# Mixture of experts behind Mamba and attention: when slots are padded, when the first experts are chosen, and where scatters are issued

## Chip, cores and metric

One core of one Trainium2 chip. The metric is the device time of one execution, in microseconds (us). A profile is one execution of its own.

## What is computed

One decoder layer in float32 on x of shape [2, 1024, 256], 2048 tokens. Three sublayers each take a LayerNorm of x and are added to it; the first holds a residual block of its own (Mamba, then an MLP).

```python
x = x + L0_attn(layernorm(x))        # Mamba-2 (8 heads, state 64), then an MLP of width 1024
x = x + L0_xattn(layernorm(x), ctx)  # 16 heads over 154 context rows, masked
h = layernorm(x)                     # mixture of experts: 12 experts, 3 per token
topw, sel = top_k(h @ Wg, 3); topw = softmax(topw)
cw = einsum('bsk,bske->bse', topw, one_hot(sel, 12))
u = gelu(einsum('bsd,edh->ebsh', h, Wup) + bup)             # 256 -> 1024
x = x + einsum('bse,ebsd->bsd', cw, einsum('ebsh,ehd->ebsd', u, Wdown) + bdown)
```

## The kernel before

It is written by engine, each with its own program; every order between engines is a semaphore. The 2048 tokens are 16 tiles of 128 rows (`NT`), in four groups of four (`NG`, `TG`). Mamba runs group by group to about 330 us, the MLP to about 475, then attention group by group to 717 us, then the experts.

**Attention with gating.** In `att_group(g, following, gated)` each engine has 16 steps `u` per group (GpSimd's run from 4 to 20). Between the steps of group g stands the gating of the group before, `gated` = g - 1: VectorE normalises its rows (`gate_rows`, into `rowx`), picks three experts per token, and `gate_slots` gives each token its place in each expert's region of a DRAM tensor `slots` and adds to `run`, the rows that each expert has so far. From step 13 GpSimd writes the rows to `slots`, 12 scatters a group (`scatter`, L1337, one indirect DMA of 128 rows of 269 floats each: the normalised row, the token's number, its 12 weights). `scattered` ends the group with a wait until all have landed; `gate_rows` of the next waits for that. The gating of the last group runs inside the first expert pass.

**Slots.** Each of the 12 experts has `ROWS` = 2304 rows of `slots`; one more tile behind them holds pad rows alone. A tile that is only partly filled must hold pad rows behind its last token: a pad row has the number of a spare row of `out`. `pad_experts` writes two tiles of pad rows behind each expert's count (L269), when the counts of all four groups are known: twelve DMAs, six issued by SyncE and six by ScalarE.

**First expert pass.** `early_table` (VectorE, L844 to L874, at step 9 of group 3) takes the counts of the groups gated so far (three), picks the four experts with the most rows (`NV`), two full tiles of 128 of each (`VT`), and so 8 early tiles (`KA`); a tile that isn't full is replaced by the tile of pad rows. SyncE then loads the first two experts (`load_early`: 2.1 MB each; two buffers), waits for the scatters of three groups, and reads tile 0 (`read_early`, L331).

**One tile of the expert stage.** The rows are read to `xt`, turned by TensorE (`turn_tile`, L1687), copied by VectorE (`take_rows`, L815), multiplied up (L1697), Gelu on ScalarE (L1226), down (L1708), and `give_rows` on VectorE (L832 to L835) adds the bias and multiplies by the token's weight into `ysc`. GpSimd's `add_rows` (L1373) adds the 128 rows to `out` by an indirect DMA. There is one `ysc`: `give_rows` of the next tile waits for `y_gone`, which `add_rows` gives when the accumulate has landed; TensorE's down of the tile after that waits for `y_ready`; and SyncE reads the tile after next only when `give_rows` is done (`meta_ready`). After the 8 early tiles a loop over the experts runs their other tiles, at least two each, loading the next expert beside them.

The order on the two queues that the change touches, in the first pass:

```python
# SyncE                                      # GpSimd
load_early(0); load_early(1)                 add_rows(0); add_rows(1)
wait rows_out (3 groups); read_early(0)      wait pos_ready; scatter 6
wait c_out of group 3; copy it to out        add_rows(2)
read_early(1), (2), (3); load_early(2)       scatter 6
pads; read_early(4); pads; read_early(5)     add_rows(3) ... add_rows(7)
```

## Time and profile before

| | |
|---|---|
| median of three runs | 1183.1 us (1182.35 to 1183.68) |
| the profiled execution, its own time | 1187.98 us |
| its span, first to last instruction | 1186.2 us |
| TensorE matmul busy | 1002.1 us (84%) |
| VectorE, ScalarE, GpSimd busy | 538.3, 431.0, 333.7 us |
| DMA | 73.94 MB, 62 GB/s over the span |
| accumulates into `out` | 55 |
| scatters into `slots` | 48 |
| run-time pads | 6 by SyncE, 6 by ScalarE, 269.0 KB each |

Engines are PE (TensorE matmul), PEld (its weight loads), DVE (VectorE), ACT (ScalarE), POOL (GpSimd) and SP (SyncE). L1373 is line 1373 of the kernel. A busy TensorE is not one at its peak. PEclk is the granted clock as a share of 2.4 GHz; 0.50 is the lower level, 1.2 GHz. In the rows below, "[7.57 <-DMA scr<-slots]" is idle time of that engine before the instruction and what ended it; several tiles that share one buffer are named `scr` or `ps`.

### The profile page before, as it was taken

How to read it: one execution, taken by the hardware profiler on the slowest of the kernel's cores; microseconds unless marked ns; L12 is line 12 of the kernel's file. 1: busy time of each engine (PE TensorE's matmuls, PEld its weight loads, DVE VectorE, ACT ScalarE, POOL GpSimd, SP SyncE). 2: the span in 40 equal slices, each digit the busy share in tenths (PEclk: the TensorE clock that was granted, in tenths of full speed). 3: DMA queues.
4: the chain of work that ended last, by engine and by line, in shares of the span. 5: the costliest groups of instructions: out<-in, count | busy, mean ns of one | idle time of the engine just before them, and what ended most of it. 6: DMA issues, size and time to landing. Idle time of an engine off the chain costs nothing.

```text
span 1186.2 us, 18832 instructions
## 1 busy us (share of the span) xinstructions
PE 1002.1 (84%) x5692; PEld 777.2 (66%) x5693; DVE 538.3 (45%) x1290; ACT 431.0 (36%) x892; POOL 333.7 (28%) x272
## 2 busy tenths in 40 slices
PE   0897888878859999697879776869999999899995
PEld 0455454453546666576667565768888889798995
DVE  6765767657762332767786672511111111111111
ACT  1432524326312322454444333323333333333331
POOL 0150431413400100543656542332122112111221
PEclk9988998889989999898999988979999999999998
DMA  9100000000000000000111133666444444644221
GB/s 324 31 1 0 0 0 0 0 0 0 0 0 1 0 1 0 1 1 19 42 33 39 46 135 105 179 181 185 108 114 112 107 112 112 182 111 107 41 39 24
DMA packets 58153, 73.94 MB, mean 62 GB/s; under 512 B 7040, under 2 KB 51584, under 8 KB 58112
## 3 DMA queue, kind: packets, MB, share of 16 engines
q1 hardware_dynamic: 46256, 57.95, 15.6%
q0 software_dynamic: 10224, 13.83, 6.8%
q10 hardware_dynamic: 1632, 1.65, 0.5%
q8 instruction: 21, 0.34, 0.1%
q14 instruction: 20, 0.16, 0.0%
HBM read 53.92 MB, written 19.49 MB: 62 GB/s over the span
## 4 chain that ended last, share of the span: by engine, by line
PE 50%; DVE 19%; DMA 13%; issue 10%; POOL 4%; ACT 2%; DVEq 1%; POOLq 0%; SPq 0%; ACTq 0%
PE ps L1708 10%; DMA out_x<-scr 10%; PE ps L1697 9%; PE ps L1549 5%; PE ps L1557 5%; DVE reg L478 5%; PE ps L1656 3%; DVE scr L786 2%; PE ps L1505 2%; DMA scr<-slots 2%; PE ps L1490 2%; POOL slots L1337 2%; PE ps L1646 1%; PE ps L1423 1%; PE ps L1635 1%
## 5 line engine op out<-in xcount | busy, mean ns | idle before, releaser
L1226 ACT ACTIVATE reg<-ps,bup 128x128 f32<-128x128 f32 x440 | 161.8, 368 | 270.7 <-PE ps L1697 241.2
L1708 PE MATMUL ps<-r,reg 128*128 128x256 f32 x880 | 213.1, 386 | 11.9 <-DVE scr L835 11.7
L1697 PEld LDWEIGHTS ps<-scr,r 128*128 128x128 f32 x1760 | 207.6, 194 | 6.4 <-issue 3.1
L1697 PE MATMUL ps<-scr,r 128*128 128x128 f32 x1760 | 209.0, 277 | 1.7 <-issue 1.4
L1373 POOL DMA_INDIRECT out_x<-scr x55 | 85.7, 1558 | 342.7 <-DVE scr L835 236.5
L1708 PEld LDWEIGHTS ps<-r,reg 128*128 128x128 f32 x880 | 161.1, 193 | 31.5 <-DVE scr L835 13.4
L815 DVE COPY scr<-ps 128x256 f32<-128x256 f32 x56 | 23.8, 424 | 209.4 <-PE ps L1687 209.4
L1328 POOL TENSOR_TENSOR scr<-scr,smx 128x616 f32<-128x616 f32 x64 | 79.0, 1234 | 110.7 <-DVE smx L791 110.4
L1656 PE MATMUL ps<-reg,scr 128*128 128x128 f32 x640 | 86.5, 286 | 13.3 <-DVE scr L799 13.2
L1656 PEld LDWEIGHTS ps<-reg,scr 128*128 128x128 f32 x640 | 81.1, 202 | 17.2 <-issue 13.0
L832 DVE TENSOR_TENSOR scr<-ps,bdn 128x256 f32<-128x256 f32 x55 | 23.4, 425 | 128.7 <-POOLq L1377 88.7
L1183 ACT ACTIVATE scr<-ps 128x640 f32<-128x640 f32 x64 | 45.0, 703 | 84.4 <-PE ps L1646 84.4
L478 DVE SCALAR_TENSOR_TENSOR reg<-reg,colv 128x512 f32<-128x512 f32 (+1 forms) x72 | 63.8, 922 | 7.7 <-ACT reg L1049 6.6
L1549 PE MATMUL ps<-nT,r 128*128 128x512 f32 x128 | 57.9, 612 | 11.1 <-DVE rowv L674 11.1
L1282 POOL TENSOR_TENSOR scr<-consts,s_a 128x1024 f32<-128x1024 f32 x16 | 34.1, 2143 | 117.1 <-DVE s_a L514 117.1
L786 DVE TENSOR_TENSOR scr<-ps,mk 128x616 f32<-128x616 f32 x64 | 50.7, 792 | 21.3 <-PE ps L1635 12.0
L1557 PE MATMUL ps<-r,reg 128*128 128x256 f32 x256 | 56.7, 379 | 0.0
L1128 ACT ACTIVATE reg<-ps,colv 128x512 f32<-128x512 f32 x32 | 22.0, 687 | 91.8 <-PE ps L1549 91.8
L791 DVE TENSOR_REDUCE smx<-scr 128x4 f32<-128x616 f32 x64 | 50.9, 795 | 9.7 <-DVE scr L786 0.7
L1337 POOL DMA_INDIRECT slots<-scr x48 | 47.5, 989 | 25.7 <-DMA out_x<-scr 13.8
L1646 PE MATMUL ps<-consts,scr 128*128 128x128 f32 x320 | 50.6, 292 | 4.4 <-ACT scr L1183 4.4
L1557 PEld LDWEIGHTS ps<-r,reg 128*128 128x128 f32 x256 | 48.2, 190 | 8.1 <-issue 1.9
(248 smaller groups left out, 1361.4 us busy)
## 6 DMA issues: line engine op xcount, KB each, us to landing
r<-in_Wup SPq DMA_DIRECT2D x16, 1024.0 KB, 5.8
r<-in_Wdown SPq DMA_DIRECT2D x16, 1024.0 KB, 8.4
scr<-slots SPq DMA_DIRECT2D x56, 134.5 KB, 2.1
X<-in_x SPq DMA_DIRECT2D x4, 512.0 KB, 6.3
out_x<-X SPq DMA_DIRECT2D x4, 512.0 KB, 3.0
bdn<-in_bdown SPq DMA_DIRECT2D x16, 128.0 KB, 8.2
slots<-scr SPq DMA_DIRECT2D x6, 269.0 KB, 7.8
slots<-scr ACTq DMA_DIRECT2D x6, 269.0 KB, 7.5
```

What stands on the lines that cost most here:

```text
L478: ins = STT(xbc[0:pp, k, :], pre[0:pp, k, w:w + GW], tap(k, w), xbc[0:pp, k, :], ALU.mult, ALU.add)
L786: TT(sc[s][:, :, 0:S2], ps[:, 2 + 2 * half:4 + 2 * half, :].rearrange("p c (h n) -> p (c h) n", h=2)[:, :, 0:S2], mk[:, :].unsqueeze(1).to ...
L1226: A(eT[:, m, :], bank(2 + m % 4, TW), ACT.Gelu, bias=bup[s][:, m:m + 1]).then_inc(S["d_gel"], 1)
L1328: TT(sc[s][:, :, 0:S2], sc[s][:, :, 0:S2], over(smx[s][:, :], S2), ALU.subtract).then_inc(S["c_sub"], 1)
L1337: pool.indirect_dma_start(slots, bass.IndirectOffsetOnAxis(ap=posk[:, 3 * j + r:3 * j + r + 1], axis=0), rowx[:, j, :], None).then_inc(row ...
L1373: pool.indirect_dma_start(t["out"], bass.IndirectOffsetOnAxis(ap=ytok[:, r:r + 1], axis=0), ysc[:, r, :], None, compute_op=ALU.add).then_i ...
L1549: ins = mm(bank(2 + m % 4), wfc[:, k, m * P:(m + 1) * P], nT[:, k, :], start=(k == 0), stop=(k == KB - 1))
L1557: ins = mm(ps[:, 6 + j % 2, 0:D], gT[:, m, j * P:(j + 1) * P], wproj[:, m, :], start=(m == 0), stop=(m == FB - 1))
L1646: ins = pe.transpose(ps[:, 6 + kc // 4, (kc % 4) * P:(kc % 4 + 1) * P], pr[s][:, kc, :], ident)
L1656: ins = mm(ps[:, 1, q * P:(q + 1) * P], pT[s][:, kc, :], vone[:, g // GPB, kc, q, :, :].rearrange("p h n -> p (h n)"), start=(kc == 0), st ...
L1697: ins = mm(bank(2 + m % 4, TW), wup[s][:, c, m * P:(m + 1) * P], xT[:, c, :], start=(c == 0), stop=(c == KB - 1))
L1708: ins = mm(ps[:, 6 + r, 0:D], eT[:, m, r * P:(r + 1) * P], wdn[s][:, m, :], start=(m == 0), stop=(m == HB - 1))
```

## The change

`slots` is filled whole with pad rows as soon as the initial loads are issued: twelve DMAs of 2304 rows by SyncE, one for the spare tile, one for the spare rows of `out`. `padrow` moves out of the shared scratch, and VectorE makes it at the start. GpSimd waits for the fill once, ahead of attention's steps. `pad_experts`, its waits and `tabc` go.

`early_table` runs in group 2 (`EG` = 2), in three parts at steps 9, 11 and 13, behind the score work of each step; it sees the counts of groups 0 and 1. SyncE's loads of the first two experts, its wait for the scatters and read 0 move forward with it; the copy of group 2 to `out` comes behind read 0, and read 1 ahead of the wait for the last group.

`add_rows` is cut in two: `give` issues the accumulate, `landed` waits for it. In the first pass four of the last group's scatters are issued between the two, after gives 1, 2 and 3.

```diff
@@ -53,6 +53,7 @@
     KA = NV * VT
+    EG = 2
     EPS = 1e-5
...
@@ -222,14 +221,16 @@
         ytok = cut(SUB).bitcast(U32)
+        assert at[0] >= SPAN
+        padrow = cut(RW)
         eT = gT[:, :, 0:TW]


         x_in = [sem(f"x_in{g}") for g in range(NG)]
         prm_in, mlp_in, att_in = (sem(n) for n in ("prm_in", "mlp_in", "att_in"))
         exp_in = [sem(f"exp_in{s}") for s in range(2)]
-        acc_in, late_in, rows_out, pad_out, spare_out, xt_in, acc_out = (
-            sem(n) for n in ("acc_in", "late_in", "rows_out", "pad_out", "spare_out", "xt_in", "acc_out"))
+        acc_in, late_in, rows_out, pad_out, xt_in, acc_out = (
+            sem(n) for n in ("acc_in", "late_in", "rows_out", "pad_out", "xt_in", "acc_out"))
         dve_step = sem("dve_step")
...
@@ -260,14 +261,6 @@
                     yield b, gi, eng.snap(b * GPB + gi)
-
-        def pad_experts(eng, first, last):
-
-            eng.wait_ge(S["cnt_ready"], 1 + 1)
-            for e in range(first, last):
-                used = eng.value_load(tabc[0:1, e:e + 1], min_val=0, max_val=NTOK)
-                eng.dma_start(slots[ds(used + e * ROWS, 2 * TW), :].rearrange("(r p) n -> p r n", p=P),
-                              padrow.unsqueeze(1).to_broadcast([P, 2 * SUB, RW])).then_inc(pad_out, 16)

@@ -310,12 +303,17 @@

+            sp.wait_ge(S["pad_ready"], 1 + 1)
+            for e in range(E):
+                sp.dma_start(slots[e * ROWS:(e + 1) * ROWS, :].rearrange("(r p) n -> p r n", p=P),
+                             padrow.unsqueeze(1).to_broadcast([P, ROWS // P, RW])).then_inc(pad_out, 16)
+            sp.dma_start(slots[E * ROWS:E * ROWS + TW, :], padrow).then_inc(pad_out, 16)
+            sp.dma_start(t["out"][NTOK:NTOK + P, :], padrow[:, 0:D]).then_inc(acc_in, 16)
+
             acc = t["out"].rearrange("(t p) d -> p t d", p=P)
-            with sp.Fori(0, NG - 1) as g:
+            with sp.Fori(0, EG) as g:
                 sp.wait_ge(S["c_out"], TG * g + TG + 1)
                 sp.dma_start(acc[:, ds(TG * g, TG), :], X[:, ds(TG * g, TG), :]).then_inc(acc_in, 16)
-            sp.dma_start(t["out"][NTOK:NTOK + P, :], padrow[:, 0:D]).then_inc(acc_in, 16)
-            sp.dma_start(slots[E * ROWS:E * ROWS + TW, :], padrow).then_inc(spare_out, 16)

@@ -338,18 +336,19 @@
             load_early(1)
-            sp.wait_ge(rows_out, (NG - 1) * TG * 3 * 16)
-            sp.wait_ge(spare_out, 16)
+            sp.wait_ge(rows_out, EG * TG * 3 * 16)
             read_early(0)
+            for g in range(EG, NG - 1):
+                sp.wait_ge(S["c_out"], TG * g + TG + 1)
+                sp.dma_start(acc[:, TG * g:TG * g + TG, :], X[:, TG * g:TG * g + TG, :]).then_inc(late_in, 16)
+            read_early(1)
             sp.wait_ge(S["c_out"], NT + 1)
             sp.dma_start(acc[:, NT - TG:NT, :], X[:, NT - TG:NT, :]).then_inc(late_in, 16)
-            for k in range(1, 4):
-                read_early(k)
+            read_early(2)
+            read_early(3)
             sp.wait_ge(S["dn_ps"], 2 * SUB + 1)
             load_early(2)
-            pad_experts(sp, 0, 3)
             read_early(4)
-            pad_experts(sp, 3, 6)
             read_early(5)
@@ -361,7 +360,6 @@
             sp.wait_ge(rows_out, NT * 3 * 16)
-            sp.wait_ge(pad_out, E * 16)

@@ -439,6 +437,9 @@
             dve.wait_ge(prm_in, 8 * 16)
+            c(dve.memset(padrow, 0.0))
+            f()
+            dve.tensor_copy(padrow[:, D:D + 1], tokid[:, NT:NT + 1]).then_inc(S["pad_ready"], 1)
             TS(aneg[:, :], rowv[:, RO["alog"]:RO["alog"] + NH], 80.0, None, ALU.min).then_inc(S["aneg_in"], 1)
@@ -688,9 +689,6 @@

-            c(dve.memset(padrow, 0.0))
-            f()
-            c(dve.tensor_copy(padrow[:, D:D + 1], tokid[:, NT:NT + 1]))
             c(dve.tensor_copy(run, rowv[:, RO["tstart"]:RO["tstart"] + E]))
@@ -837,47 +835,49 @@

-            def early_table():
...
-                dve.tensor_copy(atab[:, NV:NV + KA], arow.rearrange("p v j -> p (v j)")).then_inc(S["early_ready"], 1)
+            def early_table(part):
+
+                f()
...
+                    c(dve.max(atop, akey))
...
+                elif part == 1:
+                    c(dve.max_index(aix, atop, akey))
...
+                else:
+                    c(TT(aoh, aoh, anum.unsqueeze(1).to_broadcast([P, E, NV]), ALU.mult))
...
+                    dve.tensor_copy(atab[:, NV:NV + KA], arow.rearrange("p v j -> p (v j)")).then_inc(S["early_ready"], 1)
...

             def att_group(g, following, gated):

                 for u in range(16):
-                    if u == 9 and following is None:
-                        early_table()
                     if u % 4 == 1 and u > 4:
@@ -891,6 +891,8 @@
                         att_scores(following, u - 12)
+                    if g == EG and u in (9, 11, 13):
+                        early_table((u - 9) // 2)
                     if following is not None and u in (1, 2):
@@ -936,7 +938,6 @@
                 f()
-                dve.tensor_copy(tabc, cnt).then_inc(S["cnt_ready"], 1)
                 c(TT(cnt, cnt, aused, ALU.subtract))
@@ -1248,8 +1249,6 @@
                 early_hidden(k)
-                if k < 6:
-                    pad_experts(act, 2 * k, 2 * k + 2)
             act.wait_ge(S["tab_ready"], 1 + 1)
@@ -1361,33 +1360,38 @@
                 att_shift(0, u)
+            pool.wait_ge(pad_out, 16 * (E + 1))
             att_group(0, 1, None)
             for g in range(1, NG - 1):
                 att_group(g, g + 1, g - 1)
             att_group(NG - 1, None, NG - 2)

-            def add_rows(k):
+            def give(k):
                 for r in range(SUB):
                     pool.wait_ge(S["y_ready"], 2 * (SUB * k + r + 1) + 1)
                     pool.sem_inc(pool_pad, 1)
                     pool.indirect_dma_start(t["out"], bass.IndirectOffsetOnAxis(ap=ytok[:, r:r + 1], axis=0),
                                             ysc[:, r, :], None, compute_op=ALU.add).then_inc(acc_out, 16)

-                    pool.wait_ge(acc_out, 16 * (SUB * k + r + 1))
-                    pool.sem_inc(S["y_gone"], 1)
-
-            pool.wait_ge(acc_in, 16 * NG)
-            add_rows(0)
-            add_rows(1)
-            pool.wait_ge(S["pos_ready"], NG + 1)
-            for n in range(6):
-                scatter(n // 3, n % 3)
-            add_rows(2)
-            for n in range(6, 3 * TG):
-                scatter(n // 3, n % 3)
-            for k in range(3, KA):
-                add_rows(k)
-            pool.wait_ge(late_in, 16)
+            def landed(k):
+                pool.wait_ge(acc_out, 16 * SUB * (k + 1))
+                pool.sem_inc(S["y_gone"], SUB)
+
+            def add_rows(k):
+                give(k)
+                landed(k)
+
+
+            pool.wait_ge(acc_in, 16 * (EG + 1))
+            for k in range(KA):
+                give(k)
+                if k == 1:
+                    pool.wait_ge(S["pos_ready"], NG + 1)
+                if 1 <= k < 4:
+                    for n in range(TG * (k - 1), TG * k):
+                        scatter(n // 3, n % 3)
+                landed(k)
+            pool.wait_ge(late_in, 16 * (NG - EG))
             pool.wait_ge(S["tab_ready"], 1 + 1)
```

## Rows read from the trace of the kernel before

**Rows 1.** By stage: stretch, length, busy us (instructions) each, PEclk, DMA share, GB/s
```profile
35.00:475.00 440.00, 386.18 (x1442) 233.66 (x1442) 247.93 (x486) 153.88 (x262) 107.30 (x80) 0.94 0.00 0
653.00:717.00 64.00, 48.45 (x359) 41.07 (x357) 41.45 (x113) 23.64 (x41) 32.09 (x31) 0.89 0.31 109
717.00:818.00 101.00, 74.99 (x460) 67.29 (x461) 27.71 (x110) 33.28 (x79) 26.03 (x23) 0.86 0.54 147
...
725.00:730.00 5.00, 4.91 (x21) 4.41 (x20) 0.46 (x2) 3.14 (x6) 0.00 (x0) 0.52 0.00 0
...
818.00:1186.00 368.00, 343.91 (x2332) 316.04 (x2330) 67.48 (x235) 136.91 (x373) 73.75 (x48) 0.99 0.42 102
```

**Rows 2.** TensorE in order of time: start, duration, line, [idle before]
```profile
698.65 2.48 PE L1656 MATMUL ps<-reg,scr 128*128 128x128 f32 x10 [5.04 <-DVE scr L799]
...
709.78 1.35 PE L1656 MATMUL ps<-reg,scr 128*128 128x128 f32 x10 [0.46 <-DVE scr L799]
...
714.26 2.40 PE L1656 MATMUL ps<-reg,scr 128*128 128x128 f32 x20
724.23 0.69 PE L1687 MATMUL ps<-consts,scr 128*128 128x128 f32 x2 [7.57 <-DMA scr<-slots]
...
725.43 3.78 PE L1697 MATMUL ps<-scr,r 128*128 128x128 f32 x16
...
730.27 1.95 PE L1697 MATMUL ps<-scr,r 128*128 128x128 f32 x16
...
735.21 0.41 PE L1687 MATMUL ps<-consts,scr 128*128 128x128 f32 x2 [1.26 <-issue]
```

**Rows 3.** VectorE in order of time, first and last operation of early_table
```profile
693.69 0.16 DVE L844 TENSOR_TENSOR scr<-scr,rowv 128x12 f32<-128x12 f32 x1
...
697.67 0.17 DVE L874 CAST scr<-scr 128x8 int32<-128x8 f32 x1
```

**Rows 4.** SyncE's DMA issues in order of time, second early read
```profile
732.68 18.77 SPq L331 DMA_DIRECT2D scr<-slots  x3
```

**Rows 5.** Chain of waits, 690 to 870 us: start, duration, what
```profile
718.64 2.52 DMA slots<-scr
...
751.39 7.57 DMA out_x<-scr
...
767.87 7.83 DMA out_x<-scr
...
784.13 8.27 DMA out_x<-scr
```

**Rows 6.** GpSimd in order of time, first expert pass
```profile
759.78 0.99 POOL L1337 DMA_INDIRECT slots<-scr  x1 [6.81 <-DMA out_x<-scr]
...
794.35 1.58 POOL L1373 DMA_INDIRECT out_x<-scr  x1 [8.60 <-DVE scr L835]
801.71 1.57 POOL L1373 DMA_INDIRECT out_x<-scr  x1 [5.77 <-DVE scr L835]
```

**Rows 7.** GpSimd in order of time, attention groups 0 and 2
```profile
489.51 1.21 POOL L1328 TENSOR_TENSOR scr<-scr,smx 128x616 f32<-128x616 f32 x1 [3.78 <-DVE smx L791]
...
656.17 0.97 POOL L1337 DMA_INDIRECT slots<-scr  x1 [0.30 <-issue]
```

**Rows 8.** Line L1373 (accumulates), 700 to 870 us: issue to landing
```profile
DMA to landing us min/median/max: 3.7/3.9/9.3
```

**Rows 9.** ScalarE's DMA queue, 690 to 820 us: packets, MB, share of 16 engines
```profile
q10 hardware_dynamic: 1632, 1.65, 4.2%
```

**Rows 10.** Line L269 (run-time pads), whole kernel: issue to landing
```profile
DMA to landing us min/median/max: 3.7/7.8/11.1
```

**Rows 11.** ScalarE in order of time, start of the kernel
```profile
26.61 1.28 ACT L1023 ACT_TABLE_LOAD   x1
```

**Rows 12.** VectorE in order of time, groups 2 and 3
```profile
635.40 0.80 DVE L786 TENSOR_TENSOR scr<-ps,mk 128x616 f32<-128x616 f32 x1 [0.83 <-PE ps L1635]
...
661.51 0.16 DVE L703 COPY scr<-tokid 128x4 f32<-128x4 f32 x1
```

More of the change, by code:

```diff
@@ L153, in build @@
         ygat = [cut(DI) for _ in range(2)]
-        at[0] = 0
+        SPAN, at[0] = at[0], 0
         qT = cut(KB * GW).rearrange("p (k n) -> p k n", k=KB)
@@ L179, in build @@
         rowx = cut(TG * RW).rearrange("p (j n) -> p j n", j=TG)
-        padrow = cut(RW)
         lg = cut(TG * E).rearrange("p (j n) -> p j n", j=TG)
@@ L201, in build @@
         tab = cut(2 * E + 1).bitcast(I32)
-        tabc = cut(E).bitcast(I32)
         tilef = cut(MT)
@@ L239, in build @@
                      "k_flat v_flat kv_ready c_var c_n c_sc cx_ready c_out c_max "
-                     "d_var d_n d_lg d_shift sel_ready pos_taken pos_ready cw_ready cnt_ready early_ready tab_ready xT_ready meta_ready y_sum y_ready aneg_in").split()
+                     "d_var d_n d_lg d_shift sel_ready pos_taken pos_ready cw_ready pad_ready early_ready tab_ready xT_ready meta_ready y_sum y_ready aneg_in").split()
         pe_names = ("nT_ps dt_ps x_ps z_ps c_ps xT_ps bg_ps seg_ps off_ps st_ps y_ps yT_ps op_ps "
@@ new lines, in early_table @@
+            def early_table(part):
+                f()
+                if part == 0:
+                    tstart = rowv[:, RO["tstart"]:RO["tstart"] + E]
+                    f()
+                    c(TT(acnt, run, tstart, ALU.subtract))
+                    f()
+                    c(STT(akey, acnt, 16.0, iota12[:, :], ALU.mult, ALU.add))
+                    f()
+                    c(dve.max(atop, akey))
+                    f()
+                elif part == 1:
+                    c(dve.max_index(aix, atop, akey))
+                    c(TS(ahas[:, :, 0], atop[:, 0:NV], 16.0 * TW, None, ALU.is_ge))
+                    c(TS(ahas[:, :, 1], atop[:, 0:NV], 32.0 * TW, None, ALU.is_ge))
+                    f()
+                    c(dve.tensor_copy(aixf, aix))
+                    c(TT(anum, ahas[:, :, 0], ahas[:, :, 1], ALU.add))
+                    f()
+                    c(TT(aoh, over(iota12[:, :], NV), aixf[:, 0:NV].unsqueeze(1).to_broadcast([P, E, NV]), ALU.is_equal))
+                    c(TS(anum, anum, float(TW), None, ALU.mult))
+                    for j in range(VT):
+                        c(TS(arow[:, :, j], aixf[:, 0:NV], float(ROWS), float(j * TW - E * ROWS), ALU.mult, ALU.add))
+                    f()
+                else:
+                    c(TT(aoh, aoh, anum.unsqueeze(1).to_broadcast([P, E, NV]), ALU.mult))
+                    c(TT(arow, arow, ahas, ALU.mult))
+                    c(dve.tensor_copy(atab[:, 0:NV], aixf[:, 0:NV]))
+                    f()
+                    c(dve.tensor_reduce(aused, aoh, AX, ALU.add))
+                    c(TS(arow, arow, float(E * ROWS), None, ALU.add))
+                    f()
+                    c(TT(astep[:, 1:E], aused[:, 1:E], aused[:, 0:E - 1], ALU.subtract))
+                    c(dve.tensor_copy(astep[:, 0:1], aused[:, 0:1]))
+                    f()
+                    c(TS(astep[:, 1:E], astep[:, 1:E], float(ROWS), None, ALU.add))
+                    f()
+                    dve.tensor_copy(atab[:, NV:NV + KA], arow.rearrange("p v j -> p (v j)")).then_inc(S["early_ready"], 1)
```

31 lines of the change are left out of this document (removed).

## The prediction, on record before the changed kernel ran

> **What bounds the kernel now.** I read the busy time by stage first [rows 1]. From 35 to 475 us (Mamba, then the MLP) the DMA engines are idle to two places. From 818 us on TensorE is busy 343.91 of 368 us: that is the main expert loop, 47 tiles (55 accumulates in the page, less the 8 early ones), so 343.91 / 47 = 7.3 us of matmul per tile, and little is left to win. Between them stand the last attention group (653 to 717 us) and the first expert pass (717 to 818 us, 101 us for 8 tiles, which would be 59 us at 7.3), both with TensorE at three quarters and at a granted clock of 0.89 and 0.86 on the mean. The change works in these two stages, so I looked at them line by line: first TensorE's order of time with what ended each idle stretch [rows 2], then the engines that it waits for.
>
> Three things end last there. (a) In the last attention group TensorE stands 5.04 us before L1656 at 698.65 and then runs it in 2.48 us, where the same ten matmuls after a short wait take 1.35 [rows 2]; VectorE is then in `early_table`, from 693.69 to 697.84 [rows 3]. (b) Attention's matmuls end at 714.26 + 2.40 = 716.66; the first tile is turned only at 724.23, after 7.57 us of waiting for its rows, the next 16 records of L1697 take 3.78 us instead of 1.95 (the granted clock of 725 to 730 us is 0.52, near the lower of its two levels, 1.2 GHz [rows 1]), and the second tile costs 1.26 us more [rows 2], since its read is issued only at 732.68, behind the wait for the end of attention [rows 4]. (c) In the pass itself the chain of waits goes through the accumulates into `out`: 7.57, 7.83 and 8.27 us from issue to landing [rows 5], and between the first two and their successors stand six scatters each, which GpSimd starts only after the landing (the first at 759.78 stands for both [rows 6]).
>
> **The change part by part.** I keep the clock of the trace of before and hold the end of attention at 716.66 first; its shift is added after.
>
> *First pass chosen a group earlier, its end (b).* The expert choice now rests on groups 0 and 1, so the first tile's rows are scattered by group 2's end and read during group 3. The 7.57 us go to zero, with the slow clock behind them (3.78 - 1.95 = 1.83). The second read stands ahead of the wait for `c_out` of the last group, so the 1.26 us go too: 7.57 + 1.83 + 1.26 = **10.7 us**. What is late next there is VectorE's copy of the turned tile, some tenths that TensorE fills with attention's last output. Gives 0 and 1 move by 10.7: give 1 from 751.39 to 740.7.
>
> *Scatters under the landing (c).* After give 1 there are 4 scatters instead of 6, issued before the wait. One takes 0.97 + 0.30 us [rows 7], so four take 5.1 and, with give's own 1.6 us, end before give 1 lands at 740.7 + 7.57 = 748.3. From a landing to the next give VectorE and GpSimd need 794.35 - (784.13 + 8.27) = 1.95 us [rows 5, 6]. Give 2 comes at 748.3 + 1.95 = 750.2; before, 767.87. Its landing isn't in the trace as it will be: it can't be seen before 1.6 + 5.1 = 6.7 us, the issue of its own give and scatters, and the longest seen is 9.3 [rows 8]; two of the landings with an expert's weights beside them were 7.6 and 8.3. I take 6.9, near the floor, because load 2 should be nearly through by then and the pads are gone. Give 3: 750.2 + 6.9 + 1.95 = 759.1 (784.13 before). Load 3 lies beside it, so 8.27 stays: give 4 at 759.1 + 8.27 + 1.95 = 769.3 (794.35). Give 5 follows at the old distance of 7.36: 776.7, before 801.71 [rows 6]. **25.0 us** in all for the pass, the 10.7 among them. From there the steps repeat as before, so the shift reaches the end.
>
> A rule speaks for the longer end of that landing. On the row, an accumulate takes 3.9 us in the middle and up to 9.3 [rows 8]. The Trainium skill, DMA: Bandwidth & Descriptors, section "Queues, rings and completion order", says that a completion's semaphore write is strongly ordered: it lands only after every earlier write of that DMA engine, on whichever queue. By it give 2 also waits for the four scatters ahead of it and what is left of load 2, and its landing would be some 7.8 us rather than 6.9; the sum would be one microsecond smaller.
>
> *Pads.* Twelve run-time pads (6 on SP's queue ahead of tile reads 4 and 5, 6 on ScalarE's between tiles) leave the pass, 1.65 MB of them on ScalarE's queue [rows 9]. They are part of what made landing 2 and read 4 late; I count nothing beyond the landings above. In their place SP issues 12 fills of 2304 rows of 1076 bytes, 29.7 MB, after the initial loads, at about 31 us. The packets of ScalarE's pads took 4.2% of 16 engines over 130 us for 1632: 53 ns each, so 27,648 take 92 us [rows 9], in a stretch where the DMA share is 0.00 [rows 1]. GpSimd waits for it ahead of the fifth shift of attention, at 489.51 [rows 7]: 458 us of room. Were each 269 KB of it to take the shortest landing of a pad, 3.7 us [rows 10], one after the other, nine per expert for twelve experts, it would be 400 us: still covered. So 0. Behind SP's wait for `pad_ready` stand only attention's output copies. The two VectorE operations that make `padrow` sit ahead of a step that waits for a table load of ScalarE ending at 27.89 [rows 11]; some half a microsecond, covered; without that cover it is lost once.
>
> *Early table moved (a).* Group 3 loses its 4.15 us and the slow matmuls behind them, 2.48 - 1.35: 5.3, of which I take **5.0**, as GpSimd's shifts between scatters become late next. Group 2 gets the table in three parts, in places where VectorE idles 0.83 us (before L786 at 635.40) and more [rows 12]: I add **0.7**; the bounds are 0 and the whole 4.15.
>
> *Weights and scatters in group 2.* The table is now done at about 650 us, so two experts' weights are loaded from then on, against the last scatters of group 1, the last of which is issued at 656.17 [rows 7]. With no weights beside it such a scatter is through 2.52 us after its issue at 718.64 [rows 5]; VectorE asks for it in `gate_rows` at 661.51 [rows 12], and GpSimd's `scattered` stands ahead of group 3's shifts. Under load an accumulate gains 7.57 - 3.9 = 3.7 us, so the scatter would be through at 656.17 + 2.5 + 3.7 = 662.4: I add **1.0**; the bounds are 0 and, with 9.3 us, 4.
>
> Also moved: group 2's copy to `out` behind read 0, and `late_in` counts two: neither is waited for before tile 8. The choice itself: I ran the reference's router on its inputs. After two groups the four most used experts have 528, 509, 297 and 283 rows, after three 787, 676, 411 and 394: the same four (two change places), all with two full tiles, so 55 tiles as before.
>
> Sum: 25.0 + 5.0 - 0.7 - 1.0 = **28.3 us**. The profiled execution took 1187.98 us, 1.8 over its span and 4.9 over the median of 1183.1. It becomes 1159.7, the median **1154.8**.
>
> **Rivals.** *The scatters lengthen the landing that should hide them.* GpSimd writes their rows while the accumulate reads and writes its own; if landings 2, 3 and 4 end only after the fourth scatter has landed, each takes 6.7 + 2.5 = 9.2 to 6.7 + 7.6 = 14.3 us. At 11.5 that is 4.6 + 3.2 + 3.2 = 11 us less: 1166. Against it: six scatters ahead of landings 2 and 3 left them within 0.7 us of landing 1 [rows 5].
> *Group 2 pays for the early loads:* bound 4 instead of 1, plus a slow clock of one: 1159; inside the range.
> *Slower: the fill isn't done in time.* Place: GpSimd's wait ahead of 489.51. Below 29.7 MB / 458 us = 65 GB/s every further microsecond delays attention; below 61 GB/s (28.3 us late) the kernel is slower than before; at 55 GB/s it gives 540 - 458 = 82 us, 1237. Against it: 53 ns a packet, and the bound of 400 us.
> *It doesn't do what it says:* fewer than 8 full early tiles would cost 7.3 us each; the counts exclude it but for rounding.
>
> **How the numbers follow.** Forecast 0.70; long landings 0.15; group 2 pays 0.06; fill late 0.04; something that I don't see in Mamba or the start, about no change 0.03 and slower 0.02. Range: shorter by no table cost (0.7), no collision (1.0), shorter landings 3 and 4 (6.7 each, some 3) and less slow clock in the pass (2): 1148, I write 1147. Longer by the collision (3), the table (3.4), landing 2 at 9.3 (2.4), landing 3 (1), and a late read 4 (1): 1166. A difference of 0.2% (2.4 us) is about what a measurement of this kernel can tell. Faster 0.91, same 0.03, slower 0.06.
>
> **What would show it.** No idle time before L1687 at attention's end; give 2 less than 10 us after give 1 and give 3 less than 10 after that; no `early_table` in group 3 and TensorE's wait before L1656 under 1.5 us; the fill over before 200 us; in group 3 `gate_rows` no later against the group's start than now by more than 2 us. I am wrong if landings 2 to 4 exceed 10 us, if group 3 starts late by 4 us, or if GpSimd waits at its fifth shift.

## The result, and the profile after

| | before | after |
|---|---|---|
| median | 1183.39 us (1182.35 to 1188.24, 4 runs) | 1154.62 us (1152.34 to 1157.36, 4 runs) |
| the profiled execution, its span | 1187.98, 1186.2 us | 1154.6, 1152.8 us |
| ratio of the times | | 0.975 [0.9716, 0.9784] |

The forecast was 1154.8. The sum behind it has to be held against the profiles: they differ by 1186.2 - 1152.8 = 33.4 us of span, the sum had 28.3. The medians differ by 28.8, because the profiled execution of before was some 4.6 us over its median and that of after was at its median. So a nearly exact median doesn't show that the terms were right, and some of them were not.

The stages come first, as in [rows 1]: stretch, length, busy us (instructions) of TensorE, its weight loads, VectorE, ScalarE and GpSimd, granted clock, DMA share, GB/s. The stretches are 35 to 475 us, the last attention group, the first expert pass up to give 7, and the main loop. (Give k is the accumulate of early tile k, counted from 0; its landing is the time from its issue until it is through.)

```profile
35.00:475.00 440.00, 387.29 (x1442) 234.16 (x1442) 247.25 (x484) 153.58 (x262) 106.21 (x80) 0.93 0.26 66
655.00:710.00 55.00, 45.99 (x344) 39.61 (x345) 36.72 (x89) 22.95 (x39) 28.92 (x28) 0.91 0.33 119
710.00:786.00 76.00, 66.81 (x461) 60.95 (x460) 27.96 (x109) 32.72 (x78) 27.32 (x24) 1.00 0.52 152
786.00:1153.00 367.00, 343.89 (x2334) 316.19 (x2333) 67.60 (x235) 137.20 (x373) 73.93 (x48) 0.99 0.42 102
```

The pass is 76 us long instead of 101, for the same 460 matmul records, now at a granted clock of 1.00 of 2.4 GHz instead of 0.86. The last attention group is 55.4 us (654.91 to 710.27) instead of 62.1 (654.59 to 716.66). The main loop is what it was. From 35 to 475 us the DMA engines now carry the fill, and TensorE's busy time there is 1.1 us longer.

TensorE in order of time (start, duration, line, [idle before and what ended it]), beside [rows 2]; L1660 was L1656, L1691 was L1687, L1701 was L1697:

```profile
694.07 1.35 PE L1660 MATMUL ps<-reg,scr 128*128 128x128 f32 x10 [0.86 <-ACT scr L1184]
...
707.87 2.40 PE L1660 MATMUL ps<-reg,scr 128*128 128x128 f32 x20
710.11 0.38 PE L1691 MATMUL ps<-consts,scr 128*128 128x128 f32 x2
...
711.52 2.05 PE L1701 MATMUL ps<-scr,r 128*128 128x128 f32 x16
714.28 1.95 PE L1701 MATMUL ps<-scr,r 128*128 128x128 f32 x16
...
717.79 0.38 PE L1691 MATMUL ps<-consts,scr 128*128 128x128 f32 x2
...
747.82 0.41 PE L1691 MATMUL ps<-consts,scr 128*128 128x128 f32 x2 [2.60 <-issue]
...
765.72 0.41 PE L1691 MATMUL ps<-consts,scr 128*128 128x128 f32 x2 [3.17 <-issue]
```

The 5.04 us before L1656 are 0.86. The first tile is turned right behind attention's last matmuls: the 7.57 us are gone, the 3.78 us of slow L1697 are 2.05, and the second turn waits for nothing. Two new stalls stand before tiles 4 and 6. The profile puts them down to issue, that is to nothing that it shows, so one has to ask what else became late. SyncE's queue (start, time until the last issue of the line, line) and GpSimd's pass, beside [rows 4, 6]:

```profile
734.75 0.38 SPq L275 DMA_DIRECT2D r<-in_Wup  x1
735.24 0.41 SPq L275 DMA_DIRECT2D r<-in_Wdown  x1
735.83 0.44 SPq L275 DMA_DIRECT2D bup<-in_bup  x1
736.46 0.55 SPq L276 DMA_DIRECT2D bdn<-in_bdown  x1
743.08 8.96 SPq L329 DMA_DIRECT2D scr<-slots  x2
```

```profile
733.93 1.58 POOL L1373 DMA_INDIRECT out_x<-scr  x1 [10.42 <-DVE scr L833]
736.61 0.99 POOL L1336 DMA_INDIRECT slots<-scr  x1 [1.09 <-DVE scr L770]
...
743.35 2.17 POOL L1373 DMA_INDIRECT out_x<-scr  x1 [1.90 <-DVE scr L833]
...
751.97 1.62 POOL L1373 DMA_INDIRECT out_x<-scr  x1 [1.38 <-DVE scr L833]
...
761.31 1.61 POOL L1373 DMA_INDIRECT out_x<-scr  x1 [2.65 <-DVE scr L833]
769.85 1.57 POOL L1373 DMA_INDIRECT out_x<-scr  x1 [6.93 <-DVE scr L833]
```

Issue to landing of three transfers of that stretch, in this order: give 2 (issued at 743.35), read 4 (743.08), and the load's last part, the down bias `bdn` (736.46).

```profile
DMA to landing us min/median/max: 4.9/4.9/4.9
...
DMA to landing us min/median/max: 4.7/4.7/4.7
...
bdn<-in_bdown SPq DMA_DIRECT2D x1, 128.0 KB, 10.9
```

Load 2 is through at 736.46 + 10.9 = 747.4. Read 4 lands at 747.8 and give 2 at 748.2, both just behind it. A read takes 2.1 us in the median; the 2.6 us that read 4 takes beyond that are TensorE's stall. Give 2, which I had expected to end last after 6.9 us, is through in 4.9; VectorE's next bias add waits 0.68 us for TensorE, not for the accumulate. Tile 6 repeats it behind load 3 (4.6 us from issue to landing).

Measured from attention's end (716.66 before, 710.27 after) the gives say where the pass gained:

| | before | after | won | predicted |
|---|---|---|---|---|
| give 1 | 34.73 | 23.66 | 11.1 | 10.7 |
| give 2 | 51.21 | 33.08 | 18.1 | 17.7 |
| give 3 | 67.47 | 41.70 | 25.8 | 25.0 |
| give 4 | 77.69 | 51.04 | 26.7 | 25.0 |
| give 5 | 85.05 | 59.58 | 25.5 | 25.0 |

### The profile page after: what moved, and what is told of

It reads as the page before. It is cut to its first block, busy times and chain, and to the rows that moved or that the text cites. A ratio compares the mean times of both kernels' runs of the same rounds, so it can differ in the third digit from the quotient of the medians.

```text
span 1152.8 us, 18765 instructions
## 1 busy us (share of the span) xinstructions
PE 994.2 (86%) x5692; PEld 771.3 (67%) x5693; DVE 541.8 (47%) x1289; ACT 430.7 (37%) x892; POOL 332.7 (29%) x272
## 4 chain that ended last, share of the span: by engine, by line
PE 55%; DVE 19%; DMA 10%; issue 9%; ACT 2%; POOL 2%; DVEq 1%; POOLq 0%; SPq 0%; ACTq 0%
PE ps L1712 12%; PE ps L1701 10%; DMA out_x<-scr 8%; PE ps L1553 5%; PE ps L1561 5%; DVE reg L479 5%; PE ps L1660 3%; DVE scr L784 2%; PE ps L1509 2%; PE ps L1494 2%; DMA scr<-slots 2%; PE ps L1650 2%; PE ps L1472 1%; PE ps L1427 1%; PE ps L1485 1%
## 5 line engine op out<-in xcount | busy, mean ns | idle before, releaser
L1712 PE MATMUL ps<-r,reg 128*128 128x256 f32 x880 | 209.1, 380 | 1.6 <-DVE scr L833 1.5
L1701 PEld LDWEIGHTS ps<-scr,r 128*128 128x128 f32 x1760 | 205.0, 192 | 6.8 <-issue 4.1
L1701 PE MATMUL ps<-scr,r 128*128 128x128 f32 x1760 | 206.4, 275 | 2.5 <-issue 2.5
L1373 POOL DMA_INDIRECT out_x<-scr x55 | 86.3, 1568 | 327.0 <-DVE scr L833 223.7
L1712 PEld LDWEIGHTS ps<-r,reg 128*128 128x128 f32 x880 | 158.6, 190 | 20.0 <-DVE scr L833 2.8
L1660 PE MATMUL ps<-reg,scr 128*128 128x128 f32 x640 | 86.5, 286 | 9.0 <-DVE scr L797 8.0
L1660 PEld LDWEIGHTS ps<-reg,scr 128*128 128x128 f32 x640 | 81.0, 201 | 13.0 <-issue 7.7
L1553 PE MATMUL ps<-nT,r 128*128 128x512 f32 x128 | 57.9, 612 | 11.1 <-DVE rowv L675 11.1
L1561 PE MATMUL ps<-r,reg 128*128 128x256 f32 x256 | 56.7, 379 | 0.0
L789 DVE TENSOR_REDUCE smx<-scr 128x4 f32<-128x616 f32 x64 | 50.9, 795 | 9.3 <-DVE scr L784 0.2
L1561 PEld LDWEIGHTS ps<-r,reg 128*128 128x128 f32 x256 | 48.2, 190 | 8.1 <-issue 1.9
L1320 POOL TENSOR_TENSOR X<-X,HR x16 | 11.6, 726 | 145.2 <-DVE HR L623 145.2
```

The source lines that it names most:

```text
L789: dve.tensor_reduce(smx[s][:, :], sc[s][:, :, 0:S2], AX, ALU.max).then_inc(S["c_max"], 1)
L1373: pool.indirect_dma_start(t["out"], bass.IndirectOffsetOnAxis(ap=ytok[:, r:r + 1], axis=0), ysc[:, r, :], None, compute_op=ALU.add).then_i ...
L1553: ins = mm(bank(2 + m % 4), wfc[:, k, m * P:(m + 1) * P], nT[:, k, :], start=(k == 0), stop=(k == KB - 1))
L1561: ins = mm(ps[:, 6 + j % 2, 0:D], gT[:, m, j * P:(j + 1) * P], wproj[:, m, :], start=(m == 0), stop=(m == FB - 1))
L1660: ins = mm(ps[:, 1, q * P:(q + 1) * P], pT[s][:, kc, :], vone[:, g // GPB, kc, q, :, :].rearrange("p h n -> p (h n)"), start=(kc == 0), st ...
L1701: ins = mm(bank(2 + m % 4, TW), wup[s][:, c, m * P:(m + 1) * P], xT[:, c, :], start=(c == 0), stop=(c == KB - 1))
```

## The experiments

In these texts "the pass" is the time from attention's end to give 5: 85.05 us before, 59.58 after. Theory: the change is three separate gains (pads out of the pass, the earlier choice, scatters under the landings) and the fill costs nothing. Rivals: scatters lengthen the landings that hide them; the fill or the table in group 2 gives time back; and, as the prediction had it, the pads' removal is worth nothing beyond a shorter landing 2.

**Scatters behind the landing again.**

```diff
                 give(k)
+                landed(k)
...
-                if 1 <= k < 4:
-                    for n in range(TG * (k - 1), TG * k):
+                if 1 <= k < 3:
+                    for n in range(6 * (k - 1), 6 * k):
                         scatter(n // 3, n % 3)
-                landed(k)
```

> The changed kernel with the last group's scatters back where they were: six after the landing of give 1, six after that of give 2, none under a landing. Theory (the prediction's steps): the waiting time behind landings 1 and 2 returns, 25.0 - 10.7 = 14.3 us less about 1 to 3 us, since the run-time pads no longer lengthen the landings; 1166 to 1169 us. Rival (the pads in the pass were what made it slow, and where the scatters stand matters little): 1157 to 1160 us.

1164.87 us (1161.84 to 1166.03), ratio 0.9836 [0.9809, 0.9863], between the two ranges; the pass 68.10. GpSimd in order of time, gives 1 and 2:

```profile
734.50 1.58 POOL L1373 DMA_INDIRECT out_x<-scr  x1 [10.43 <-DVE scr L833]
742.80 0.99 POOL L1336 DMA_INDIRECT slots<-scr  x1 [6.71 <-DMA out_x<-scr]
...
749.62 0.97 POOL L1336 DMA_INDIRECT slots<-scr  x1 [0.30 <-issue]
750.89 1.61 POOL L1373 DMA_INDIRECT out_x<-scr  x1 [0.30 <-issue]
755.36 0.98 POOL L1336 DMA_INDIRECT slots<-scr  x1 [2.86 <-DMA out_x<-scr]
```

GpSimd waits for the landing, issues six scatters, and gives without a pause. Moving them is worth 8.5 us of the pass and 10 of the median, not 14.3. Scatters lengthen the landings little: the landings of gives 1 to 3 are 7.5, 4.9 and 7.4 us with four scatters behind each, and 7.5, 3.7 and 6.8 here. That rival, which had some 11 us, falls.

**The choice a group later.** The other order is kept, with EG = 3, the table whole in group 3, and read 1 behind the wait for attention's end.

```diff
-    EG = 2
+    EG = 3
...
-            read_early(1)
             sp.wait_ge(S["c_out"], NT + 1)
             sp.dma_start(acc[:, NT - TG:NT, :], X[:, NT - TG:NT, :]).then_inc(late_in, 16)
+            read_early(1)
...
```

> The changed kernel with the first pass chosen late again: the table in one piece at step 9 of group 3, from three groups' counts, read 0 behind group 2's scatters, read 1 behind the end of attention; the fill and the scatters under the landings stay. Theory: the 10.7 us at the start of the pass and the 6.4 us by which attention ends earlier in the changed kernel's trace both return; 1170 to 1173 us. Rival (most of the wait for the rows would be hidden by attention's last output anyway, or the slow clock behind it is what counts): 1160 to 1165 us.

1176.01 us (1167.40 to 1177.32), 0.9923 [0.9894, 0.9952], above both ranges; the pass 69.96. The executions lie far apart, so the same kernel was run again:

> The late choice once more, with more rounds: its five times ran from 1167.4 to 1177.3 us, and its profiled execution was the shortest of them. Theory (steps add up: 10.4 us of the pass and 4 to 7 of attention): median 1167 to 1172 us. Rival (late loads also disturb the pass with scatters under the landings, so that the parts do not add up): 1174 to 1178 us.

1172.05 us (1166.58 to 1176.30), 0.9906 [0.9879, 0.9932], at the upper bound of the theory; the pass 69.90. The earlier choice is worth 10.4 us of the pass. More of the 17 to 21 us between the medians lies in attention: from the end of group 1 to its own end it takes 122.0 us in the first of these traces, as in before, and 115.1 after. But it takes 123.6 in the second of these traces, and 119.0 in a second trace of the changed kernel (below), so the gain there is known only as 3.0 to 8.5 us.

**The fill alone.** Both edits above together, so that the fill is all that is left of the change.

```diff
-    EG = 2
+    EG = 3
...
                 give(k)
+                landed(k)
...
-                landed(k)
```

> Both of the above together: of the change only the fill during Mamba stands, in place of the run-time pads. Theory: the pads cost little by themselves; 1180 to 1184 us, against 1183.4 of the kernel before. Rival (pads on the queues ahead of reads 4 and 5, and between ScalarE's tiles, cost several microseconds): 1170 to 1177 us.

1178.56 us (1176.16 to 1182.21), 0.9959 [0.9931, 0.9988], between the two ranges; the pass 78.51. Chain of waits, give 2 (start, duration, what), against 7.83 us at 767.87 in [rows 5]:

```profile
764.81 3.86 DMA out_x<-scr
```

So the pads' removal by itself is worth 6.5 us of the pass, 4.0 of them in this landing: with the pads it took 7.83 us, without them 3.86. The four kernels without pads form a square. The earlier choice is worth 78.51 - 68.10 = 10.4 us without the scatters moved and 69.96 - 59.58 = 10.4 with them; the scatters are worth 78.51 - 69.96 = 8.5 without the earlier choice and 68.10 - 59.58 = 8.5 with it. So these two don't lean on each other. (That they agree to a tenth is better than the traces warrant: the changed kernel's pass itself varies by 2 us, as shown below.) That 6.5, 10.4 and 8.5 make up the 25.5 is no finding, as each is a step on one way from before to after; in what order the pads go does matter, as the pads put back will show.

**The fill twice.**

```diff
-            for e in range(E):
-                sp.dma_start(slots[e * ROWS:(e + 1) * ROWS, :].rearrange("(r p) n -> p r n", p=P),
+            for e in range(2 * E):
+                if e == E:
+                    sp.wait_ge(pad_out, 16 * E)
+                sp.dma_start(slots[e % E * ROWS:(e % E + 1) * ROWS, :].rearrange("(r p) n -> p r n", p=P),
...
-            pool.wait_ge(pad_out, 16 * (E + 1))
+            pool.wait_ge(pad_out, 16 * (2 * E + 1))
```

> The changed kernel with the whole fill done twice, one after the other, 59 MB instead of 30, until about 250 us. Theory: the fill is wholly covered by Mamba, no difference, 1153 to 1157 us. Rival (the fill takes something from Mamba's engines or from their instruction loading, which the second one takes again): 1158 us or more, and Mamba ending later than in the changed kernel by as much.

1156.27 us (1155.19 to 1158.82), 0.9771 [0.9747, 0.9796], as the theory had it: no difference that can be told from one fill. Of SyncE's queue, one fill and two:

```profile
27.10 98.39 SPq L308 DMA_DIRECT2D slots<-scr  x12
```

```profile
25.73 191.23 SPq L310 DMA_DIRECT2D slots<-scr  x24
```

Some 59 MB beside Mamba cost nothing that shows, and the wait at attention's fifth shift still has over 200 us of room.

**The table whole in group 2.**

```diff
+                    if g == EG and u == 9:
+                        for part in range(3):
+                            early_table(part)
...
-                    if g == EG and u in (9, 11, 13):
-                        early_table((u - 9) // 2)
```

> The changed kernel with the table still in group 2, but in one piece at step 9 ahead of the normalising, where it stood in group 3 before. Theory (group 2 has the same work as group 3 around step 9, so that the piece delays the normalising and TensorE's next ten matmuls by 3 to 4 us and drops the clock behind them): 1158 to 1161 us. Rival (group 2 has room, because the next group's scores fill the wait): 1154 to 1156 us.

1160.58 us (1156.56 to 1162.19), 0.9815 [0.9793, 0.9837]: 4 to 6 us by the medians, against 1156.24 and 1154.62 of the two measurements of the changed kernel. Group 2 takes 65.6 us instead of 59.8, with group 3's old stall in it (TensorE, [rows 2] at 698.65):

```profile
633.75 2.15 PE L1661 MATMUL ps<-reg,scr 128*128 128x128 f32 x10 [4.72 <-DVE scr L797]
```

Moved whole, the table takes its stall along; the gain comes with cutting it up behind the scores. Whether cutting alone would have done it in group 3 was not run.

**The pads put back.** Twelve pads of the old size, issued at the old places to a tensor that nothing reads.

```diff
             load_early(2)
+            pads(sp, 0, 3)
             read_early(4)
+            pads(sp, 3, 6)
             read_early(5)
...
                 early_hidden(k)
+                if k < 6:
+                    pads(act, 2 * k, 2 * k + 2)
```

> The changed kernel with the traffic of the twelve run-time pads put back where it was (six DMAs on SyncE's queue ahead of reads 4 and 5, six on ScalarE's after tiles 3 to 5), written to a region that nothing reads; the fill stays. Theory, as the fill alone showed it (the pass 6.5 us shorter without pads, landing 2 above all): 5 to 7 us slower than the changed kernel, 1160 to 1162 us. Rival, the prediction's own count (the pads cost nothing beyond what the landings show, and with scatters under them that is about 1 us): 1154 to 1157 us.

1168.28 us (1166.43 to 1171.40), 0.988 [0.9855, 0.9905], above both ranges; the pass 73.85, 14.3 longer than after. TensorE's two stalls before tiles 4 and 6, and from the chain of waits the landings of gives 3 and 5:

```profile
752.58 0.66 PE L1706 MATMUL ps<-consts,scr 128*128 128x128 f32 x2 [9.40 <-issue]
...
776.13 0.66 PE L1706 MATMUL ps<-consts,scr 128*128 128x128 f32 x2 [6.45 <-issue]
```

```profile
758.38 8.12 DMA out_x<-scr
...
782.09 8.37 DMA out_x<-scr
```

Pads cost more in the new order than the 6.5 us that they cost in the old. In both, read 4 stands behind load 2 and three pads on SyncE's queue. It takes 11.4 us here (issued at 741.11; TensorE's 9.40 us end as it lands), 7.8 before and 4.7 after. Before, six scatters behind the landing kept give 3 late anyway ([rows 5, 6]); in the new order TensorE waits for that read.

So pads and scatters hang together. With the pads in, the earlier choice and the moved scatters together are worth 85.05 - 73.85 = 11.2 us of the pass. If the choice has its 10.4 there too, which no run shows, less than 1 us is left for the scatters; without the pads they are worth 8.5. The pads' removal is worth 6.5 us alone and 14.3 with the scatters moved. The pair is worth 25.5 - 10.4 = 15.1, and how it is shared out depends on which is done first.

**Loads split around the reads.** To take the two new stalls away: `halves(v, k)` issues the up weights and bias of expert v, read k, then the down weights and bias, and each half has a semaphore of its own, on which its own readers wait.

```diff
-            load_early(2)
-            read_early(4)
+            halves(2, 4)
...
-            load_early(3)
-            read_early(6)
+            halves(3, 6)
...
-                    act.wait_ge(exp_in[s], 4 * 16 * (ep + NV // 2) + 4 * 16)
+                    act.wait_ge(exp_in[s], 2 * 16 * (ep + NV // 2) + 2 * 16)
```

> The changed kernel with early loads 2 and 3 cut in halves: up weights first, then the read of tile 4 or 6, then the down weights, each half with its own semaphore. In the changed kernel's trace TensorE waits 2.60 and 3.17 us for these reads, which take 4.7 us behind a load instead of 2.1. Theory: the two waits go to under 1 us each, and 2 to 4 us come out at the end, 1150 to 1153 us. Rival (the landing of the accumulate with a load beside it is late next at once): 1153 to 1156 us, no difference.

1147.88 us (1142.82 to 1153.04), 0.9715 [0.9691, 0.9738], faster than expected, and not for the reason expected. TensorE's stalls of the pass:

```profile
747.38 2.58 PE L1721 MATMUL ps<-r,reg 128*128 128x256 f32 x8 [2.01 <-DVE scr L842]
759.37 0.41 PE L1700 MATMUL ps<-consts,scr 128*128 128x128 f32 x2 [0.76 <-issue]
...
768.13 0.41 PE L1700 MATMUL ps<-consts,scr 128*128 128x128 f32 x2 [0.68 <-issue]
```

The waits for reads fell to 0.76 and 0.68 us, and a wait of 2.01 for `ysc`, that is for a landing, took their place: give 2, now beside the down weights, lands in 8.6 us instead of 4.9. The pass is 61.28 us, no shorter. The gain lies behind it: 374.8 us from give 5 to the end instead of 382.95. So three more kernels ask which edit made it, and the changed kernel was measured again beside two of them on the same chip.

**Own semaphores, loads in one piece.** The split kernel with the reads in their old places.

```diff
-            halves(2, 4)
+            load_early(2)
+            read_early(4)
...
-            halves(3, 6)
+            load_early(3)
+            read_early(6)
```

> The changed kernel with the loads of the pass in one piece and the reads in their old order, but with a semaphore of its own for the down weights, and with the up bias issued ahead of them. It tells apart what the split kernel gained: there the distance from give 5 to the end was 374.8 us instead of 382.95, while the pass was no shorter. If the gain belongs to the main loop, whatever the pass does, this kernel has a pass of about 59.6 us again, 375 from give 5 to the end, and some 1147. If it came from the split loads in the pass, it stays at 383 and about 1154.6.

1149.06 us (1146.32 to 1152.22), 0.9716 [0.9691, 0.9741]: the gain stays for the most part, 378.6 us from give 5 to the end. The pass is 62.2 us, not 59.6: gives 3, 5 and 6 each come a microsecond or more later behind their predecessors than in after. So it fits neither expectation whole, but the gain belongs to the main loop.

**One line of the load.** The split kernels had also moved the up bias, 4 KB, ahead of the down weights.

```diff
-                             (wdn[s], t["Wdown"].rearrange("e (k p) d -> e p k d", p=P)),
-                             (bup[s][:, :], t["bup"])):
+                             (bup[s][:, :], t["bup"]),
+                             (wdn[s], t["Wdown"].rearrange("e (k p) d -> e p k d", p=P))):
```

> The changed kernel with one edit: load_expert issues the up bias (4 KB) between the two megabytes of weights instead of behind them; one semaphore, as before. Theory A, the up half starts on its own semaphore: no gain without it, 382.9 us from give 5 to the end and about 1154.6. Theory B, the order alone: in the split kernel the accumulate beside a load landed 6.9 us after its issue instead of 8.0 (at 855.69, and 862.51 in the changed kernel), and there are about eleven loads in the main loop; then give 5 to the end is 375 and the time about 1147 here too.

1148.42 us (1145.47 to 1155.09), 0.9729 [0.9702, 0.9756], and 376.9 us from give 5 to the end: this is near theory B. No semaphore is needed. The changed kernel itself, on the same chip:

> The changed kernel itself, once more, beside the two others on the same chip. Expected at 1154.6, within 1151 to 1158; it says how much of the difference to the two others, and of the 8 us from give 5 to the end, lies in the executions and the chip rather than in the edits.

1156.24 us (1151.80 to 1159.15), 0.9772 [0.9745, 0.9798], as expected, with 382.1 us from give 5 to the end. This second trace also says how far one trace can be trusted. Its attention groups 2 and 3 take 61.0 and 58.0 us, where the first had 59.8 and 55.4. Its pass is 60.85 us; over the four kernels whose pass is the changed one's (after, this, the fill twice, the table whole) it is 59.4 to 61.4, so 2 us there prove nothing.

**The bias first.**

```diff
-            for dst, src in ((wup[s], t["Wup"].rearrange("e (k p) f -> e p k f", p=P)),
-                             (wdn[s], t["Wdown"].rearrange("e (k p) d -> e p k d", p=P)),
-                             (bup[s][:, :], t["bup"])):
+            for dst, src in ((bup[s][:, :], t["bup"]),
+                             (wup[s], t["Wup"].rearrange("e (k p) f -> e p k f", p=P)),
+                             (wdn[s], t["Wdown"].rearrange("e (k p) d -> e p k d", p=P))):
```

> The changed kernel with the up bias issued ahead of both weights: up bias, up weights, down weights, down bias. The kernel with the bias between the weights went from give 5 to the end in 376.9 us and took 1148.4 us, against 382.1 and 1156.2 for the changed kernel beside it. There the down weights are issued 1.0 us behind the up weights instead of 0.48. If the gain comes of that gap, this kernel, whose two weights stand next to each other again, loses it: 382 to 383 us and some 1155. If it comes of the bias being out from between the down weights and the down bias, or of the load ending sooner, it stays: about 377 and 1148.

1148.29 us (1145.42 to 1155.35), 0.9725 [0.9695, 0.9754], and 374.3 us: the gap between the two weights is not the cause; both places of the bias ahead of the down weights do. Chain of waits in the main loop at a load, first the changed kernel, then this one:

```profile
862.51 8.00 DMA out_x<-scr
...
872.28 2.20 DMA scr<-slots
```

```profile
860.12 7.01 DMA out_x<-scr
...
868.90 2.17 DMA scr<-slots
```

The accumulate beside a load lands in 7.0 us instead of 8.0, and it is on the chain there. In ten of the main loop's eleven expert changes the next give follows 9.3 to 10.1 us behind it, where the changed kernel took 10.1 to 10.8. From give 5 to the end the four traces with the bias ahead of the down weights take 374.3 to 378.6 us, and the ten with it behind them 382.1 to 385.0. Why 4 KB behind the down weights lengthen the landing, the runs don't tell. The four kernels with the edit have medians of 1147.9 to 1149.1, against 1154.6 and 1156.2 for the changed kernel, though single executions overlap. They can't be told from each other, so the simplest, one moved line, is the version to take.

## Why the prediction came out where it did

- **Start of the pass, 10.7:** It came out as 11.1 at give 1, by the steps told: there is no idle time before L1691 at 710.11, no slow L1701, and no wait at the second turn.
- **Scatters under the landing, 14.3 more, and pads nothing:** The sum held (25.0 against 25.5), but the attribution failed. The failed step is "I count nothing beyond the landings above", where the pads had got no more than the 0.9 us by which landing 2 was taken shorter (6.9 for 7.83). The runs show 6.5 us for the pads taken out alone and 14.3 with the scatters moved; the scatters have their 8.5 only once the pads are gone. I had subtracted from gives of before that contained the pads, and so had booked their removal under the scatters.
- **Landing 2 at 6.9:** It took 4.9 and ended nothing. Give 3 came 8.6 us after give 2 instead of 8.9, because read 4, which I had only put into the range (1 us), held TensorE for 2.60. Two errors nearly cancelled. The rule weighed there (the Trainium skill, DMA: Bandwidth & Descriptors, "Queues, rings and completion order", that a completion is seen only after earlier writes of its DMA engine on any queue) agrees with read 4, give 2 and read 6, all through within 0.9 us behind the load's end. But a load that merely keeps the DMA engines busy (a share of 0.91 from 736 to 747 us) would look the same, and no run separates the two. My 7.8 from that rule was wrong because load 2 ended at 747.4, 4.1 us after give 2's issue.
- **Landing 3 at 8.27, give 5 at the old distance:** Landing 3 took 7.4, and give 5 came 8.54 us behind give 4 instead of 7.36, as read 6 was late too. Again one error made up for the other.
- **Group 3, -5.0; group 2, +0.7; weights against scatters, +1.0:** The net was -3.3 predicted and -6.4 in the profile (group 3 lost 6.7 us, group 2 took 59.8 against 59.9). The collision did not appear: VectorE's `gate_rows` of group 3 starts at 662.61 straight behind its maximum (L789, 661.90 + 0.80), so it waited for no scatter. The table's cost did appear, but behind the end of group 2: TensorE's first wait in group 3 is 1.66 us instead of 0.92. Whether it is won back lies with the clock. Here are TensorE's first wait of group 3 and its wait before the second scores (L1635, after L1639): before, after, and in the second trace of the changed kernel:

```profile
655.51 0.44 PE L1671 MATMUL ps<-consts,scr 128*128 128x128 f32 x2 [0.92 <-DVE scr L799]
...
665.02 1.41 PE L1635 MATMUL ps<-kbd,scr 32*128 32x308 f32 x8 [3.30 <-DVE scr L786]
```

```profile
656.57 0.44 PE L1675 MATMUL ps<-consts,scr 128*128 128x128 f32 x2 [1.66 <-DVE scr L797]
...
666.13 0.80 PE L1639 MATMUL ps<-kbd,scr 32*128 32x308 f32 x8 [0.64 <-DVE scr L784]
```

```profile
655.11 0.44 PE L1675 MATMUL ps<-consts,scr 128*128 128x128 f32 x2 [1.67 <-DVE scr L797]
...
665.58 1.41 PE L1639 MATMUL ps<-kbd,scr 32*128 32x308 f32 x8 [0.56 <-DVE scr L784]
```

Before, TensorE waits 3.30 us, and some matmuls at the lower clock, 1.2 GHz, follow (L1635 takes 1.41 us instead of 0.80; mean granted clock 0.89 from 665 to 680). After, the lower clock lies ahead of that wait (mean 0.69 from 655 to 666), where TensorE has to wait for VectorE anyway, and the matmuls behind it run at 1.00. In the second trace the lower clock lasts beyond the wait (0.83 from 664.5 to 678.5). So of the 6.7 us of group 3, 5.3 are the stall and the slow L1656 behind it, of which I took 5.0; 0.6 are the next matmuls at the lower clock, which I had left out; and 0.8 are this shift of the clock, net of the table's cost. In the second trace groups 2 and 3 together won 3.0 us (119.0 against 122.0), near the 3.3 predicted: 3.9 us of this term differ between two executions of one kernel.

- **Fill, 0:** This held. 92 us was the estimate; the 12 DMAs of 2421 KB went at mostly 265 to 292 GB/s, and the DMA engines were quiet from about 139 us, 350 us before the wait. Mamba ended 0.41 us later than before (the first matmul behind it at 329.83 instead of 329.43), but with the fill twice that matmul came at 328.31, so the fill doesn't explain it.
- **Against the median:** 28.3 was predicted, and the profiles differ by 33.4. The 5.1 are 3.1 in attention, 0.5 in the pass and 1.5 in the main loop, and by about as much the profiled execution of before had been over its median. I had subtracted that surplus as if it were the same in both kernels. So that the median was hit to 0.2 us is luck.

Of the rivals, longer landings (0.15) were refuted by the landings and a late fill (0.04) by the doubled fill. "Group 2 pays" named a late scatter, for which nothing waited; what group 2 did cost was the 0.7 us of the table at its end, and 5.8 us with the whole table there.

## What to carry to other kernels

Before you subtract a step from a trace, ask which other edit of the same change is already inside the intervals that you subtract from. A sum may hold while its terms are wrong, and only undoing one part at a time shows it. Undo a part from either end, too: here the pads were worth 6.5 us taken out first and 14.3 put back last. Take a second trace of the same kernel before you explain a few microseconds; here one term moved by 3.9. When a landing is covered, look at the reads that share the queues with a load: here they were next, and they hid under "issue". The order inside a load mattered here where something else on the path landed beside it, so it is worth trying the small transfers ahead of the large ones.

## What the chip showed that I had not expected

Moving one 4 KB transfer ahead of a 1 MB one in each expert's load took the kernel from 1156.24 to 1148.42 us. And two small operations of VectorE stretched until a GpSimd operation beside them ended. The rows show VectorE's table parts in group 2, then GpSimd in the same stretch, then the same L858 where GpSimd was idle (the table whole, VectorE):

```profile
641.84 1.90 DVE L858 TENSOR_TENSOR scr<-iota,scr 128x48 f32<-128x48 f32 x1
...
649.28 1.88 DVE L871 TENSOR_TENSOR scr<-scr 128x11 f32<-128x11 f32 x1
```

```profile
642.43 1.22 POOL L1327 TENSOR_TENSOR scr<-scr,smx 128x616 f32<-128x616 f32 x1
...
649.89 1.23 POOL L1327 TENSOR_TENSOR scr<-scr,smx 128x616 f32<-128x616 f32 x1
```

```profile
631.04 0.21 DVE L858 TENSOR_TENSOR scr<-iota,scr 128x48 f32<-128x48 f32 x1
```

The two of VectorE end at 643.74 and 651.16, GpSimd's at 643.65 and 651.12. The Trainium skill, SBUF — State Buffer, "Who interferes with whom", says that a VectorE instruction with two inputs in SBUF contends with a GpSimd instruction that reads SBUF, since its second input comes through a shared read interface; these rows agree. The second of them was not free: the table's last part ends some 1.7 us later by it, and TensorE's first wait in group 3 (1.66 us instead of 0.92, above) is for VectorE. In the whole table only L846 was stretched (1.21 us).
